# LoRA's second part in one piece behind the second main group

**Profile.** The page is one execution under the profiler, slowest core; times in us unless marked ns, Lnnn a source line. Parts: engine busy times, 40 slices in busy tenths (PEclk is TensorE's granted clock), DMA queues, the critical chain, the costliest instruction groups (busy, mean ns, idle before and its releaser), DMA issues.

```text
span 289.6 us, 5056 instructions
## 1 busy us (share of the span) xinstructions
PE 280.4 (97%) x1365; PEld 213.1 (74%) x1365; DVE 234.5 (81%) x365; ACT 172.6 (60%) x308; POOL 191.5 (66%) x159
## 2 busy tenths in 40 slices
PE   8988999999999999999999999999999999999995
PEld 3336568888668778878787878877887788788762
DVE  1759949999899987988789978998798979975565
ACT  2266678546694568657775568456955777355211
POOL 1144194786799738994599449963999369925802
PEclk9999999999999999999999999999999999999999
DMA  7999650040321134032314123213303220012012
GB/s 223 235 371 397 177 134 1 2 91 0 111 73 41 54 139 116 2 91 99 96 62 91 75 78 103 60 38 137 109 0 91 107 74 0 1 75 72 0 72 75
DMA packets 15687, 27.32 MB, mean 94 GB/s; under 512 B 4676, under 2 KB 9284, under 8 KB 15414
## 3 DMA queue, kind: packets, MB, share of 16 engines
q1 hardware_dynamic: 14804, 26.82, 30.8%
q10 hardware_dynamic: 866, 0.29, 0.4%
HBM read 19.23 MB, written 4.19 MB: 81 GB/s over the span
## 4 chain that ended last, share of the span: by engine, by line
PE 91%; DVE 3%; issue 2%; ACT 2%; DVEq 0%; ACTq 0%
PE ob L341 10%; PE rb L341 10%; PE rb L342 10%; PE rb L343 10%; PE ob L342 10%; PE ob L343 10%; PE xb L341 4%; PE xb L343 4%; PE xb L342 4%; PE ob L555 3%; PE tb L464 3%; PE tb L500 3%; PE tb L495 2%; PE xb L413 1%; PE ob L352 1%
## 5 line engine op out<-in xcount | busy, mean ns | idle before, releaser
L1246 POOL TENSOR_TENSOR wo_lo<-w_sum,wo_hi 128x512 fp32r<-128x512 f32 x32 | 47.8, 1514 | 32.4 <-ACT wo_hi L758 32.4
L751 ACT ACTIVATE hid_hi<-rb 128x512 fp32r<-128x512 f32 x64 | 38.1, 595 | 48.3 <-PE rb L343 48.1
L1063 DVE SCALAR_TENSOR_TENSOR hid_lo<-rb,hid_hi 128x512 fp32r<-128x512 f32 x64 | 43.8, 685 | 26.2 <-ACT hid_hi L751 26.0
L1246 POOL TENSOR_TENSOR wi_lo<-w_sum,wi_hi 128x512 fp32r<-128x512 f32 x32 | 44.8, 1421 | 29.6 <-ACT wi_hi L758 29.4
L341 PE MATMUL ob<-hid_hi,wo_hi 128*128 128x512 f32 x128 | 52.0, 406 | 0.3
L341 PE MATMUL rb<-x_hi,wi_hi 128*128 128x512 f32 x128 | 50.7, 396 | 0.0
L342 PE MATMUL ob<-hid_lo,wo_hi 128*128 128x512 f32 x128 | 50.1, 391 | 0.0
L343 PE MATMUL ob<-hid_hi,wo_lo 128*128 128x512 f32 x128 | 50.0, 391 | 0.0
L342 PE MATMUL rb<-x_lo,wi_hi 128*128 128x512 f32 x128 | 49.9, 390 | 0.0
L343 PE MATMUL rb<-x_hi,wi_lo 128*128 128x512 f32 x128 | 49.9, 390 | 0.0
L341 PEld LDWEIGHTS ob<-hid_hi,wo_hi 128*128 128x128 f32 x128 | 24.1, 188 | 6.6 <-issue 1.9
(11 more groups left out here) (169 smaller groups left out, 559.4 us busy)
## 6 DMA issues: line engine op xcount, KB each, us to landing
scratch<-xT_dram SPq DMA_DIRECT2D x8, 512.0 KB, 9.7
xn<-xn_dram SPq DMA_DIRECT2D x8, 512.0 KB, 4.0
out_dram<-scratch SPq DMA_DIRECT2D x7, 512.0 KB, 2.7
x_next<-x SPq DMA_DIRECT2D x14, 224.0 KB, 2.5
la_raw<-la_expert_dram SPq DMA_DIRECT2D x8, 320.0 KB, 4.1
lb_raw<-lb_expert_dram SPq DMA_DIRECT2D x8, 320.0 KB, 4.9
wc_raw<-wc_dram SPq DMA_DIRECT2D x8, 256.0 KB, 2.6
wi<-wi_dram SPq DMA_DIRECT2D x1, 1024.0 KB, 11.6
```

Source lines behind the costliest of these rows:

```text
L751: act.activation(hid_hi[:, k % 2, :], rb[k % 2][:, :], ACT.Relu).then_inc(s["hid_hi_done"], 1)
L1063: v.scalar_tensor_tensor(out=hid_lo[:, k % 2, :], in0=rb[k % 2][:, :], scalar=0.0, in1=hid_hi[:, k % 2, :].bitcast(F32), op0=ALU.max, op1= ...
L1246: pool.tensor_tensor(wfold(FOLDS[i], "lo"), w_sum[:, i % WS, :], wfold(FOLDS[i], "hi").bitcast(F32), ALU.subtract).then_inc(s["w_lo_done"], 1)
```

**Starting point.**

| what | value |
|---|---|
| time, median of 3 | 292.65 us |
| time of the profiled execution | 291.44 us |
| its span | 289.6 us |
| TensorE matmul (PE), busy | 280.4 us, 97% |
| VectorE (DVE), busy | 234.5 us, 81% |
| GpSimd (POOL), busy | 191.5 us, 66% |
| ScalarE (ACT), busy | 172.6 us, 60% |
| granted TensorE clock | 9 of 10 or more in all 40 slices |
| PE waiting for VectorE's la at the wo folds (L500) | 0.6 us, once |

**Reference program.**

```python
hidden_i = einsum('bsd,fd->bsf', x, wi) + ALPHA * einsum('bsr,fr->bsf', einsum('bsd,rd->bsr', x, common_wi_a), common_wi_b)
hidden_i += _expert_lora(x, expert_ids, experts_wi_a, experts_wi_b)
hidden_i = relu(hidden_i)
hidden_o = einsum('bsf,df->bsd', hidden_i, wo) + ALPHA * einsum('bsr,dr->bsd', einsum('bsf,rf->bsr', hidden_i, common_wo_a), common_wo_b)
hidden_o += _expert_lora(hidden_i, expert_ids, experts_wo_a, experts_wo_b)
```

**Patch.** The second and third parts of the LoRA factors become one, first la in one piece of 1024 columns, then lb in one of 256. In all steps but the first and the last, ScalarE rounds it behind the second relu of the hidden layer, and VectorE splits it behind the present batch's last two weight sums and ahead of the third hidden split. In the prologue and the first step it keeps about its old place, in one piece. The semaphore counts four pieces for each batch in place of five.

```diff
@@ -191,14 +191,7 @@
         NFOLD = len(FOLDS)
         fold_at = {f: i for i, f in enumerate(FOLDS)}
 
-        LORA = [[("la", slice(0, D)), ("lb", slice(0, F))],
-                [("lb", slice(F, F + D)), ("la", slice(D, D + F // 2))],
-                [("la", slice(D + F // 2, D + F))]]
-        NLORA = 5
-
-        def lora_count(n, g):
-
-            return NLORA * n + 2 * g
+        LORA = [(slice(0, D), slice(0, F)), (slice(D, D + F), slice(F, F + D))]
 
         def group(n):
             return 0 if isinstance(n, int) and n in GROUPS[0] else 1
@@ -256,7 +249,7 @@
 
             def load_lora(n):
                 expert = sp.value_load(ids[0:1, ds(n + B, 1)], min_val=0, max_val=NEXP - 1)
-                need(sp, s["lora_done"], NLORA * n)
+                need(sp, s["lora_done"], 4 * n)
                 for raw, expert_d in ((la_raw, la_expert_d), (lb_raw, lb_expert_d)):
                     sp.dma_start(raw[4 * RC:, :], expert_d[ds(expert, 1)].rearrange("e r n -> (e r) n")).then_inc(s["ld_lora"], 16)
 
@@ -480,9 +473,7 @@
 
                 i = fold_at[f]
                 if i in (0, 2):
-                    pe.wait_ge(s["lora_done"], lora_count(n, i // 2) + 2)
-                elif i == 6:
-                    pe.wait_ge(s["lora_done"], lora_count(n, 2) + 1)
+                    pe.wait_ge(s["lora_done"], 4 * n + i + 2)
                 first = isinstance(n, int) and n == 0
                 if first and i < 2:
                     pe.wait_ge(s["scol_done"], i + 1)
@@ -739,9 +730,9 @@
 
                 if g == 0:
                     act.wait_ge(s["ld_lora"], 2 * 16 * (n + 1))
-                need(act, s["fold_mm"], NFOLD * n - (0 if g else 2))
-                for name, cols in LORA[g]:
-                    part, raw, i = (la, la_raw, 0) if name == "la" else (lb, lb_raw, 1)
+                need(act, s["fold_mm"], NFOLD * n - 2 + 2 * g)
+                for i, cols in enumerate(LORA[g]):
+                    part, raw = ((la, la_raw), (lb, lb_raw))[i]
                     act.activation(part[:, cols], raw[:, cols], ACT.Copy,
                                    scale=cf[:, CF_SIGN + i:CF_SIGN + i + 1]).then_inc(s["lora_hi_done"], 1)
 
@@ -795,7 +786,6 @@
             tanh(1)
             split_wc(0)
             round_lora(0, 1)
-            round_lora(0, 2)
             split_w(0, 0)
             split_x1(0)
             split_w(0, 1)
@@ -814,6 +804,8 @@
                 if not first and not last:
                     round_lora(n, 0)
                 relu_hidden(b, 1)
+                if not first and not last:
+                    round_lora(n, 1)
                 if first:
                     split_w(b, 4)
                     split_w(b, 5)
@@ -840,9 +832,9 @@
                     round_carry(n)
                     exps(n)
                 relu_hidden(b, 3)
-                round_lora(n, 1)
+                if first:
+                    round_lora(n, 1)
                 relu_hidden(b, 4)
-                round_lora(n, 2)
                 split_w(n, 0)
                 split_w(n, 1)
                 split_wc(n)
@@ -1024,13 +1016,11 @@
                                            in1=xn[:, ds(n & 1, 1), j, 0:D].rearrange("p o d -> p (o d)"), op0=ALU.mult,
                                            op1=ALU.add).then_inc(s["x1_done"], 1)
 
-            def split_lora(n, g, places=(0, 1)):
-
-                for at, (name, cols) in enumerate(LORA[g]):
-                    if at not in places:
-                        continue
-                    part, raw, i = (la, la_raw, 0) if name == "la" else (lb, lb_raw, 1)
-                    v.wait_ge(s["lora_hi_done"], lora_count(n, g) + at + 1)
+            def split_lora(n, g):
+
+                for i, cols in enumerate(LORA[g]):
+                    part, raw = ((la, la_raw), (lb, lb_raw))[i]
+                    v.wait_ge(s["lora_hi_done"], 4 * n + 2 * g + i + 1)
                     v.scalar_tensor_tensor(out=part[:, cols], in0=raw[:, cols], scalar=cf[:, CF_LO + i:CF_LO + i + 1],
                                            in1=part[:, cols].bitcast(F32), op0=ALU.mult, op1=ALU.add).then_inc(s["lora_done"], 1)
 
@@ -1141,7 +1131,6 @@
             reaction()
             split_x1(0)
             split_lora(0, 1)
-            split_lora(0, 2)
             split_x2(0, (0,))
             split_x2(0, (1,))
             v.wait_ge(s["ld_wo"], 16)
@@ -1180,6 +1169,8 @@
                     return
                 if first:
                     scan_before(1)
+                else:
+                    split_lora(n, 1)
                 split_hidden(b, 2)
                 add_w(n, 0)
                 if second:
@@ -1191,12 +1182,12 @@
                     add_w(n, 1)
                 split_p(n)
                 split_hidden(b, 3)
-                split_lora(n, 1)
+                if first:
+                    split_lora(n, 1)
                 split_hidden(b, 4)
                 finish_x1(n, 0)
                 add_w(n, 2)
                 add_w(n, 3)
-                split_lora(n, 2)
                 if first:
                     finish_x1(n, 1)
                     split_hidden(b, 5)
```

**Forecast.** The prediction took TensorE to be the bound, busy for 97% of the span. Its terms, 2.4 + 0.6 - 1.3 - 0.4, summed to 1.3 us faster, giving 291.3 us, range 289.9 to 293.2.

**Effect.** New time over old: 1.0322, so slower.

The changed kernel takes 304.62 us, the median of four runs from 300.35 to 309.85, against 292.76 us before (292.63 to 293.0). Median against median this is slower by 11.9 us, 4.1%, where 0.5% faster was forecast. The ratio of 1.0322 (interval 1.0262 to 1.0382), slower by 3.2%, leaves out the two longest runs, which lie more than 1.5% above the shortest. The spread of 9.5 us between single runs is new; before it was 0.4 us in four runs, and 3.0 us in the 23 runs beside the first experiments. The profiled execution, of 304.97 us, has a span of 303.2 us, 13.6 us longer than before.

A forecast was written before the change was run, and what follows sets the result against it.

The forecast's parts named there:

- TensorE is the bound and only its stalls count: Whole kernel: TensorE is busy for 97% of the span at full granted clock, so only its stalls can change.
- Moving the last la piece from ahead of the normalisation wins 0.4 us per step: Steady steps: x1n comes over 1 us sooner, its 0.19 us wait goes, layer 1's stall partly; 2.4 us won over six.
- The early split meets GpSimd's two splits: Early place, ahead of the third hidden split: engines take turns on SBUF; 0.1 to 0.3 us lost per step, about 1.3 over six.
- The second step wins 0.6 us and loses 0.4: Second step: TensorE's single 0.6 us wait for la goes; meeting GpSimd's splits costs some more there, say 0.4 us.
- Quadratic, issued earlier, meets GpSimd's splits and gives back a part of layer 1's gain: Ahead of layer 1: its stall, about 0.3 us beyond a normal gap, goes only in part; 0.4 us per step still won.
- The strongest other side: Early place: GpSimd first, la and lb each wait one split, hidden's split over 1 us late in six steps; slower given 0.15.

**Why the prediction was wrong.**

The change made the kernel slower (median 304.62 against 292.76 us; by 3.2% without its two longest runs) because an elementwise instruction of VectorE, `quadratic`, which combines two 128 x 1024 tensors in SBUF, was shut out by a gapless row of GpSimd splits, which read SBUF too. In two of seven steps of the trace it took 8.06 us where it had taken 1.56. In VectorE's list the split of x1 stands behind it, and TensorE's layer 1 needs that split: TensorE stood for 5.3 us, then ran at about half clock, where nine starts of matmuls took 3.77 us in place of 2.07: 1.7 us more. Each such step was 6.4 to 6.6 us longer than before, together 13.0 of the 13.6 us by which the span grew.

That this is the cause is shown by a run: with the change whole, and GpSimd alone made to wait for quadratic in the middle of its row, the kernel took 293.02 us against 293.0 before, with every quadratic at or under 2.2 us. That two tensors in SBUF matter is seen beside it: VectorE's 64 splits of the hidden layer, with one operand in PSUM and one in SBUF, took 0.66 to 0.69 us in the changed kernel, with GpSimd at work or not. Across traces of the changed kernel and of variants with all of the moved LoRA work early, the span goes with the number of steps lost in this way (lock-outs): 288.9 and 293.9 us with none, 297.4 and 297.8 with one, 303.2 with two, 317.7 with four.

Point by point:

- *TensorE is the bound and only its stalls count.* Right. The loss is TensorE's stalls, and the clock that fell behind them; the prediction had no term for the clock.
- *Moving the last la piece from ahead of the normalisation wins 0.4 us per step.* The mechanism was right, and the size near. The wait of TensorE for x1n (the normalised attention output) went, and the fifth, sixth and seventh step, without a lock-out, took 0.0, 0.3 and 0.9 us less than before. With only that piece moved behind x1's split the kernel took 291.2 us against 293.0, ratio 0.9923: about 0.3 us for each of six steps.
- *The early split meets GpSimd's two splits: la first, one split, lb, hidden's split just in time, 0.1 to 0.3 us lost per step.* The order was right: la 1.27 us, GpSimd's pair 3.64 us in place of 2.55, lb 1.51. The loss was less: no wait of TensorE for that hidden split in any step but the second (0.3 us). With lb and half of la at the early place the kernel took 291.75 us, ratio 0.9951, so the early place is not what cost the time.
- *The second step wins 0.6 us and loses 0.4.* The 0.6 us for la went, but the split of `coef` (coefficients of the attention), also with two tensors in SBUF, came to lie beside a product on GpSimd: 2.93 us in place of 0.91, and TensorE waited 2.0 us for p_lo, which stands behind it. The loss was undersized: this step was 0.8 us longer, where these two terms made it 0.2 us shorter.
- *Quadratic, issued earlier, meets GpSimd's splits and gives back a part of layer 1's gain.* This is the step that failed. It took from the trace before, where lb had waited for one GpSimd instruction only, that the two engines take turns, and so priced the meeting at one split at most. In the runs VectorE can lose turn after turn: here it waited from 162.48 through the rest of one split and four whole instructions, and ended 1.08 us behind the last.
- *The strongest other side: GpSimd gets in first at the early place, about 297 us.* The direction and the rule (GpSimd first) were near, but the place was not: the early pieces never lost more than one turn. The loss sat 13 us later, at quadratic.

The Trainium skill, page "SBUF — State Buffer", section "Who interferes with whom", says that a VectorE instruction with two SBUF inputs contends with a GpSimd instruction that reads SBUF, that the port pair which the two share is an exclusive lock, and that the order of issue decides which of them blocks. The traces agree for the length of one instruction: quadratic at 200.12 waited until the split ended at 200.97, and then the next split took 2.29 us in place of 1.28. The waits of 8.06 us, through the ends of four GpSimd instructions, go beyond one.

What stays open is why VectorE loses several turns in one step and gets in at the first in the next. The place in time does not tell: 1.6 to 1.7 us behind the start of GpSimd's row quadratic was locked out in two steps of the changed kernel and let in in two; with most of LoRA at its old place, the last la piece behind x1's split and a copy ahead of GpSimd's row that put quadratic at the same 1.6 us, it was never locked out (288.07 us); and 0.6 us later, with a short reduction on VectorE ahead of it, lock-outs went on (304.47 us). The earlier load of the next LoRA factors is not it: with that load at its old time all four loop steps of the trace were locked out. Half of LoRA early together with an early quadratic showed no lock-out in its trace (292.07 us), but quadratic met the row at another place there in the loop's steps. Lock-outs were traced only where the whole second part lay at the early place, and only in the four steps that run in the kernel's loop, the third to the sixth: eight in four traces, none in the second and the seventh, where quadratic meets the row at other places. What links these is not shown.

**What to carry to other kernels.**

An operation that reads two tensors from SBUF on VectorE, issued into a gapless row of GpSimd work that reads SBUF, can wait for the whole row and not for one instruction of it; on the critical path it is priced by the row's length, or the row is given a wait on it. Freeing an engine earlier also moves all that follows in its list to another neighbour, so look at what each later instruction now runs beside. Single runs of one kernel that lie far apart (9.5 us over four runs and 17 over ten, where the kernel before had 3 us over 23) pointed here to a race between engines, and single traces then differ in the number of steps that lose it.

**What the runs showed of the hardware.**

- An instruction of VectorE with two tensors in SBUF can be kept waiting over several GpSimd instructions on end (8.06 us through the ends of four), and with its start at the same place in the row to within 0.1 us it is let in at the first end (1.95 us).
- Behind a 5.3 us stand of TensorE the granted clock was at about half (a mean of 0.53 over the 4.4 us around the first ten matmuls), which cost 1.7 us more, a third of the stand's length again.
- A copy of 0.8 us added to GpSimd in each step but the first and the last, in the kernel with the last la piece behind x1's split, went with a shorter time: 288.07 us, where the kernel before took 292.4 beside it; without the copy it was 291.2 us, where the kernel before took 293.0 on another chip. Why is open.
